# Moving 32 x 32 squares through HBM on GpSimd's queue, in a five-sweep graph kernel

**Profiler page.** How to read it: one execution, slowest core, us unless ns; L and a number is a source line. 1 busy time by engine, 2 the same in 40 slices (tenths; PEclk the granted TensorE clock), 3 DMA queues, 4 the chain that set the end, 5 groups by cost and what they waited for, 6 DMA issues and landing times.

```text
span 968.1 us, 13116 instructions
## 1 busy us (share of the span) xinstructions
PE 949.5 (98%) x4164; PEld 756.8 (78%) x4164; DVE 694.7 (72%) x856; ACT 499.3 (52%) x620; POOL 32.6 (3%) x43
## 2 busy tenths in 40 slices
PE   7999999999999899999999999999999999999998
PEld 3466778888887688888887888888788888888887
DVE  5999989998986555555575665555766555588996
ACT  1266566656555354443454443444444443567884
POOL 0111011010110000000000000000000000000000
PEclk9999999999999899999999999999999999999999
DMA  9998989887775556764755755765476664869993
GB/s 342 407 370 313 344 311 353 288 326 242 239 231 164 167 188 227 246 224 125 288 190 166 282 200 190 282 225 180 160 277 227 244 220 128 285 215 315 403 409 112
DMA packets 112401, 244.61 MB, mean 253 GB/s; under 512 B 49232, under 2 KB 53840, under 8 KB 112336
## 3 DMA queue, kind: packets, MB, share of 16 engines
q1 hardware_dynamic: 104544, 227.39, 67.0%
q0 software_dynamic: 3520, 14.16, 4.0%
q10 hardware_dynamic: 4272, 2.23, 0.8%
HBM read 236.91 MB, written 2.10 MB: 247 GB/s over the span
## 4 chain that ended last, share of the span: by engine, by line
PE 90%; SPq 3%; DMA 3%; DVE 1%; ACT 1%; issue 1%; ACTq 0%; DVEq 0%
PE p_cur L918 17%; PE p_cur L920 16%; PE p_cur L919 16%; PE p_next L918 10%; PE p_next L920 10%; PE p_next L919 10%; PE p_cur L903 5%; SPq L366 3%; DMA raw<-a_pieces 2%; PE p_first L1001 1%; PE p_rows L956 1%; PE p_turn L990 1%; PE p_deg L967 1%; DMA nat<-nat 1%; PE p_cur L941 1%
## 5 line engine op out<-in xcount | busy, mean ns | idle before, releaser
L623 DVE TENSOR_TENSOR a_lo<-raw,a_hi 128x1024 fp32r<-128x1024 f32 x377 | 457.0, 1235 | 188.7 <-ACT a_hi L455 181.9
L455 ACT ACTIVATE a_hi<-raw 128x1024 fp32r<-128x1024 f32 x377 | 386.9, 1054 | 269.3 <-PE p_next L920 246.3
L918 PE MATMUL p_cur<-a_hi,v_hi 128*128 128x512 f32 x740 | 295.2, 399 | 0.4 <-issue 0.4
L920 PE MATMUL p_cur<-a_hi,v_lo 128*128 128x512 f32 x740 | 289.2, 391 | 0.0
L919 PE MATMUL p_cur<-a_lo,v_hi 128*128 128x512 f32 x740 | 288.7, 390 | 0.0
L918 PE MATMUL p_next<-a_hi,v_hi 128*128 128x512 f32 x448 | 178.8, 399 | 6.2 <-DVE v_lo L720 6.2
L920 PE MATMUL p_next<-a_hi,v_lo 128*128 128x512 f32 x448 | 175.1, 391 | 0.0
L919 PE MATMUL p_next<-a_lo,v_hi 128*128 128x512 f32 x448 | 174.9, 390 | 0.0
L918 PEld LDWEIGHTS p_cur<-a_hi,v_hi 128*128 128x128 f32 x740 | 139.3, 188 | 32.1 <-issue 3.6
L919 PEld LDWEIGHTS p_cur<-a_lo,v_hi 128*128 128x128 f32 x740 | 139.3, 188 | 31.1 <-issue 2.6
L920 PEld LDWEIGHTS p_cur<-a_hi,v_lo 128*128 128x128 f32 x740 | 139.1, 188 | 29.6
(11 more groups left out here) (127 smaller groups left out, 399.4 us busy)
## 6 DMA issues: line engine op xcount, KB each, us to landing
raw<-a_pieces SPq DMA_DIRECT2D x415, 512.0 KB, 5.6
nodes<-a_nodes POOLq DMA_DIRECT2D x12, 512.0 KB, 5.7
nodes<-a_nodes POOLq DMA_DIRECT2D x8, 640.0 KB, 7.1
nat<-nat SPq DMA_DIRECT2D x288, 16.0 KB, 1.9
vt<-x_t SPq DMA_DIRECT2D x8, 256.0 KB, 6.2
yt<-x_nat SPq DMA_DIRECT2D x7, 256.0 KB, 10.7
out<-nat ACTq DMA_DIRECT2D x7, 256.0 KB, 9.3
nodes<-a_nodes POOLq DMA_DIRECT2D x4, 384.0 KB, 6.2
```

Of the source, the lines that this page charges most:

```text
L455: nc.scalar.activation(a_hi[:, slot(i), :], raw[:, i % RAW_SLOTS, :], ACT.Copy).then_inc(hi_ready, 1)
L623: nc.vector.tensor_tensor(a_lo[:, slot(i), :], raw[:, i % RAW_SLOTS, :], a_hi[:, slot(i), :].bitcast(F32), ALU.subtract).then_inc(lo_ready, 1)
L918: nc.tensor.matmul(bank[:], vh, hi, start=starts and t == 0, stop=False)
L920: ins = nc.tensor.matmul(bank[:], vl, hi, start=False, stop=ends and t == PT - 1)
```

**Old kernel.**

- median of 3 runs: 967.31 us (966.94 to 967.55)
- profiled execution: 970.31 us, its span 968.1 us
- PE busy: 949.5 us, 98% of the span
- DVE busy: 694.7 us, 72%
- ACT busy: 499.3 us, 52%
- POOL busy: 32.6 us, 3%
- TensorE's waits for `v_lo`, L720: 4 times, 6.2 us, the longest 3.8 us
- granted TensorE clock over the span: 0.996
- moves of squares, L366: 288 issues of 16 KB, 0.60 us each on SyncE
- VectorE's turn of the squares, L855: 0.63 to 0.72 us a row
- one DMA issue on GpSimd, L428: 0.54 us

**Computes.**

```python
# layer 0
A1 = a * A;  diagonal(A1) += 1 - a
h = relu((A1 / A1.sum(axis=1)) @ x @ W.T + b)
x = layernorm(x + h)
# layer 1: Chebyshev terms, K = 5
t0, t1 = x, A @ x
for _ in range(2, 5):
    tn = 2.0 * (A @ t[-1]) - t[-2]
y = sum(coeff[k] * (t[k] @ theta[k]) for k in range(5))
out = layernorm(x + y)
```

**Modification.** The squares of a queued row go to a scratch tensor in HBM, `bounce`, by one DMA of 256 KB, and come back by four DMAs of 64 KB, all on GpSimd's queue, which waits in between for the first to have landed. The squares are laid out by column of squares, so that each of the four transfers fills 32 partitions. Rows 3 to 6 of the first sweep become queued rows too, with stages of their own: VectorE turns their squares, and ScalarE copies what lands to `yt`, where TensorE's four transposes stood before. VectorE's and ScalarE's split of a landed row reads and writes through the permuted view `by_square`.

```diff
-    return NB <= g < (SWEEPS - 1) * NB and 1 <= g % NB <= NB - 2
+    return g < (SWEEPS - 1) * NB and (1 if g >= NB else 3) <= g % NB <= NB - 2
...
+                if by_queue(g):
+                    stages = CLOSING_QUEUED
...
+CLOSING_QUEUED = [(0, "deg"), (4, "w"), (6, "dev"), (7, "rstd"), (11, "norm"), (13, "turn"), (20, "land"), (21, "first")]
...
-        squares, tiles = nat[:, 0, :], nat[:, 1, :]
+        def squares(g):
+            return nat[:, (g + 1) % 2 if g < NB else 0, :]
+
+        def tiles(g):
+            return nat[:, g % 2 if g < NB else 1, :]
+
         SQ = 32
+        NSQ = P // SQ
+
+        def by_square(ap):
+
+            return ap.rearrange("p (t c e) -> p c t e", t=MT, c=NSQ)
+
+        def wait_landed(eng, k):
+            eng.wait_ge(landed, 16 * NSQ * k)
...
-            def move_squares(g):
-
-                k = queue_at[g]
-                sp.wait_ge(squares_turned, k + 1)
-                if k == 0:
-                    sp.wait_ge(turned, turned_due[NB])
-                else:
-                    sp.wait_ge(v_lo_ready, queue_rows[k - 1] + 1)
-                for p in range(P // SQ):
-                    for c in range(P // SQ):
-                        sp.dma_start(
-                            tiles[c * SQ:(c + 1) * SQ, :].rearrange("i (t f) -> i t f", t=MT)[:, :, p * SQ:(p + 1) * SQ],
-                            squares[p * SQ:(p + 1) * SQ, :].rearrange("i (t n) -> i t n", t=MT)[:, :, c * SQ:(c + 1) * SQ],
-                        ).then_inc(landed, 16)
-
             for i, pc in enumerate(pieces):
-                for g in queue_rows:
-                    if i == steps[g]["last"] + RAW_SLOTS + AHEAD + 1:
-                        move_squares(g)
...
+            def move_squares(g):
+
+                k = queue_at[g]
+                pool.wait_ge(squares_turned, k + 1)
+                if g >= NB and queue_rows[k - 1] < NB:
+                    pool.wait_ge(turned, turned_due[NB])
+                    pool.wait_ge(vt_copied, NB)
+                elif k > 0:
+                    pool.wait_ge(v_lo_ready, queue_rows[k - 1] + 1)
+                pool.dma_start(bounce, squares(g)).then_inc(bounced, 16)
+                pool.wait_ge(bounced, 16 * (k + 1))
+                for c in range(NSQ):
+                    pool.dma_start(
+                        tiles(g)[c * SQ:(c + 1) * SQ, :].rearrange("n (b e) -> n b e", b=NSQ),
+                        bounce.rearrange("(b n) (c e) -> c n b e", b=NSQ, c=NSQ)[c],
+                    ).then_inc(landed, 16)
...
+                if g >= 1 and g - 1 in queue_at:
+                    move_squares(g - 1)
                 pool.wait_ge(summed, in_sum[sum_last[g]])
                 if g >= 1:
                     pool.wait_ge(deg_done, g)
                 nc.gpsimd.tensor_tensor(half_sum[:], col_sum[:, 0:BLK], col_sum[:, BLK:PW],
                                         ALU.add).then_inc(halved, 1)
+            for g in queue_rows:
+                if g >= NB:
+                    move_squares(g)
...
+                elif kind == "land" and s == 0:
+                    wait_landed(act, queue_at[g] + 1)
+                    nc.scalar.activation(by_square(yt[:, col(n)]), tiles(g).rearrange("p (c t e) -> p c t e", t=MT, c=NSQ),
+                                         ACT.Copy).then_inc(vt_copied, 1)
+                elif kind == "turn" and s == 0 and g not in queue_at:
                     act.wait_ge(turned, turned_due[g])
                     nc.scalar.copy(yt[:, col(n)], p_turn[:]).then_inc(vt_copied, 1)
                 elif kind == "first":
                     act.wait_ge(first_done, g + 1)
                     nc.scalar.activation(v_hi[:, 1, col(n)], p_first[:], ACT.Copy).then_inc(v_hi_ready, 1)
                 elif kind == "land":
-                    act.wait_ge(landed, 16 * (P // SQ) ** 2 * (queue_at[g] + 1))
-                    nc.scalar.activation(v_hi[:, (s + 1) % 2, col(n)], tiles, ACT.Copy).then_inc(v_hi_ready, 1)
+                    wait_landed(act, queue_at[g] + 1)
+                    nc.scalar.activation(by_square(v_hi[:, (s + 1) % 2, col(n)]),
+                                         tiles(g).rearrange("p (c t e) -> p c t e", t=MT, c=NSQ),
+                                         ACT.Copy).then_inc(v_hi_ready, 1)
...
-                if g >= 2:
-                    dve.wait_ge(turned, g - 1)
+                if g - 1 in queue_at:
+                    wait_landed(dve, queue_at[g - 1] + 1)
+                if g - 2 in queue_at:
+                    dve.wait_ge(vt_copied, g - 1)
+                elif g >= 2:
+                    dve.wait_ge(turned, turned_due[g - 2])
...
+                if g in queue_at and s >= 1:
+                    high = by_square(v_hi[:, (s + 1) % 2, col(n)])
+                    nc.vector.tensor_tensor(by_square(v_lo[:, (s + 1) % 2, col(n)]),
+                                            tiles(g).rearrange("p (c t e) -> p c t e", t=MT, c=NSQ),
+                                            high.bitcast(F32), ALU.subtract).then_inc(v_lo_ready, 1)
+                    return
...
-                    dve.wait_ge(joined, g + 1)
-                    if k == 0:
-                        dve.wait_ge(turned, turned_due[NB])
+                    if s == 0:
+                        dve.wait_ge(nat_ready, MT * (g + 1))
+                        if g - 1 in queue_at:
+                            dve.wait_ge(vt_copied, g)
+                        else:
+                            dve.wait_ge(turned, turned_due[g - 1])
+                        src = nat[:, g % 2, :]
                     else:
-                        dve.wait_ge(landed, 16 * (P // SQ) ** 2 * k)
-                    nc.vector.transpose(squares, vt[:, s % 2, col(n)]).then_inc(squares_turned, 1)
-                elif kind in ("first", "land") or kind == "turn" and g >= NB:
+                        dve.wait_ge(joined, g + 1)
+                        if queue_rows[k - 1] < NB:
+                            dve.wait_ge(turned, turned_due[NB])
+                            dve.wait_ge(vt_copied, NB)
+                        else:
+                            wait_landed(dve, k)
+                        src = vt[:, s % 2, col(n)]
+                    nc.vector.transpose(squares(g).rearrange("p (c t e) -> p c t e", t=MT, c=NSQ),
+                                        by_square(src)).then_inc(squares_turned, 1)
...
+    bounce = nc.dram_tensor("bounce", (P, BLK), F32, kind="Internal").ap()
```

More of the change, by code:

```diff
@@ L168, with graph_layers @@
 ]
+CLOSING_QUEUED = [(0, "deg"), (4, "w"), (6, "dev"), (7, "rstd"), (11, "norm"), (13, "turn"), (20, "land"), (21, "first")]
 CLOSING_FIRST = [(0, "deg"), (4, "w"), (6, "dev"), (7, "rstd"), (9, "norm"), (12, "turn"), (14, "first")]
 CLOSING_LAST = [(0, "deg"), (1, "w"), (1, "dev"), (1, "rstd"), (1, "norm"), (4, "turn"), (5, "first")]
-def graph_layers(nc, a_pieces, a_nodes, x_nat, x_t, alpha, w_t, b, theta, out):
+def graph_layers(nc, a_pieces, a_nodes, x_nat, x_t, alpha, w_t, b, theta, out, bounce):
     pieces, steps = plan_pieces()
@@ L301, in graph_layers @@
         stored = [sem(f"stored{q}") for q in range(2)]
-        squares_turned, landed = sem("squares_turned"), sem("landed")
+        squares_turned, bounced, landed = sem("squares_turned"), sem("bounced"), sem("landed")
         term_hi, term_lo, term_used = sem("term_hi"), sem("term_lo"), sem("term_used")
@@ L568, in _ @@
                     act.dma_start(out[n], nat[:, q % 2, :].rearrange("p (t f) -> p t f", t=MT)).then_inc(stored[q % 2], 16)
-                elif kind == "turn" and s == 0:
+                elif kind == "land" and s == 0:
[3 more added lines that the diff above has]
+                elif kind == "turn" and s == 0 and g not in queue_at:
                     act.wait_ge(turned, turned_due[g])
@@ L718, in split_v_lo @@
                 dve.wait_ge(v_hi_ready, g + 1)
-                src = p_first[:] if s == 0 else tiles if g in queue_at else p_turn[:]
+                if g in queue_at and s >= 1:
[4 more added lines that the diff above has]
+                    return
+                src = p_first[:] if s == 0 else p_turn[:]
                 nc.vector.tensor_tensor(v_lo[:, (s + 1) % 2, col(n)], src,
@@ L849, in _ @@
                     k, s, n = queue_at[g], steps[g]["s"], steps[g]["n"]
-                    dve.wait_ge(joined, g + 1)
-                    if k == 0:
-                        dve.wait_ge(turned, turned_due[NB])
-                    else:
-                        dve.wait_ge(landed, 16 * (P // SQ) ** 2 * k)
-                    nc.vector.transpose(squares, vt[:, s % 2, col(n)]).then_inc(squares_turned, 1)
-                elif kind in ("first", "land") or kind == "turn" and g >= NB:
+                    if s == 0:
[5 more added lines that the diff above has]
+                        src = nat[:, g % 2, :]
+                    else:
+                        dve.wait_ge(joined, g + 1)
[7 more added lines that the diff above has]
```

(5 more changed lines are left out.)

**Effect.** The kernel now needs 4.7% more time.

The changed kernel takes 1012.97 us (1011.74 to 1019.87), where the kernel before took 967.43 us beside it: a ratio of 1.047 (95% interval 1.0443 to 1.0497), 4.7% slower. The profiled execution took 1012.48 us, its span 1010.5 us, against 968.1 us: 42.4 us to account for.

The account below looks back on a forecast made before the run. The prediction took TensorE to set the time. Gains of 5.5 us (wait at the second sweep's first queued row), 0.7 us (other v_lo waits) and 1.8 us (turns) sum to 8.0 us, 967.3 to 959.3 us; it predicted 959.5 us, between 956 and 965.5.

Parts of the forecast that it names:

- The four turns leave TensorE, 1.8 us gained, and the rest is hidden: First sweep, four rows: their turns leave TensorE, at most 0.60 us each, some overlapped, counted as 1.8 us gained.
- the sign: Whole kernel: the change was expected to make it faster, chance 0.78; within 0.2% 0.12, slower 0.10.
- The strongest way to the other side: First sweep: squares queue behind GpSimd's slice loads, holding TensorE some 3 us in each of four rows; about 975 us; slower 0.10.
- A landing takes 3 us, 9 us for the whole trip in the middle sweeps: Queued rows: 2.7 us of issuing and two landings of 3 us, 9 us in all, so v_lo comes some 4 us earlier.
- The forecast gain of 6.2 us in the middle sweeps: Waits for v_lo: 5.5 us from the second sweep's first queued row, 0.7 us from the other three waits.
- The 288 issues that leave SyncE were already off the path: SyncE's 288 issues were off the path except for the wait at the second sweep's first queued row; no separate gain counted.
- A long wait of TensorE costs half clock behind it: Second sweep's first queued row: a wait of about 4.0 us, then 2.7 us of half clock, 6.7 us together.
- VectorE's four extra transposes are hidden: First sweep: VectorE gets four transposes of 0.7 us, hidden while TensorE is the limit.

**Why the prediction was wrong.**

**The main cause.** Four rows of the first sweep were moved from TensorE's own transposes, 0.45 us of its time each, to a trip through HBM that takes 13 to 20 us from VectorE's turn to ScalarE's copy. TensorE needs the row 5.4 to 9.7 us after the turn. It waited 38.3 us in four waits of 8.4 to 11.4 us, and came back at half clock from each, 8.4 us more: 46.7 us, more than the whole loss of 42.4 us between the two traces; the turns saved and shorter waits in the middle sweeps gave some 5 us back. With these four rows given back to TensorE the kernel took 970.5 us, 1.0023 of the kernel before, where the change took 1.047.

**Why the trip is that long.** Three runs part it, each built on the one before it; the first two were run once. With the slice loads that feed the node degrees issued by ScalarE and not by GpSimd, the write was issued 0.3 us after the turn in every row, and the waits fell from 38.3 to 29.2 us. With SyncE made to hold the loads of `raw` (the pieces of `A` that TensorE's products are made from) on top of that, they fell to 11.8 us (983.3 us in all). With the landing planned three places later as well (a place is one use of a piece, six matmuls), they fell to 3.6 us (975.2 us, ratio 1.0074). So in this order the largest part, 17 of the 38 us, is the sharing of the way with the 512 KB loads of `raw`; the order on GpSimd's queue and the few places make 9 and 8 us more. The parts depend on the order in which they are taken away: the three places alone, in the changed kernel, took 11.9 us off the waits. In the middle sweeps the same write led to its reads 2.6 us after its issue with the DMA engines busy to 0.31 of the time, and 5.1 us after it at 0.86. The Trainium skill's page "DMA: Bandwidth & Descriptors", section "Queues, rings and completion order", says that each DMA engine takes turns between the queues that have work for it, a packet at a time. The two times above fit that; the turn-taking itself no run here shows. Whether the engines or the memory behind them were what was short stays open.

**Point by point.**

- *The four turns leave TensorE, 1.8 us gained, and the rest is hidden.* This step failed, and with it the sign. The 1.8 us came by the trace's count (four turns of 0.45 us), but the sum put the landing of these rows at nothing, and TensorE waited 38.3 us for it. The places between the turn and the landing were never turned into time: a place is six matmuls of 0.227 us, 1.36 us, and eight places from the turn to `p_first`, the product that needs the row, are some 11 us by the plan; VectorE's turn ended later than its place, and 5.4 to 9.7 us were left. A trip of 9 us, the prediction's own estimate, does not fit into that either in three of the four rows.
- *The strongest way to the other side: the squares queue behind the slice loads in a crowded memory, land late, and hold TensorE 3 us in each of four rows, about 975 us.* The mechanism was the right one, and slower was given a chance of 0.10. Its size was off: 8.4 to 11.4 us a row, and 1013 us. Nothing in the profile before supported 3 us; its 6.2 us for a transfer of 256 KB under load, taken twice over, gives 12 us of landing alone.
- *A landing takes 3 us, 9 us for the whole trip in the middle sweeps.* The medians of 3.6 us for the write and 3.4 us for the reads were not far off, but the sweep borders, where TensorE needs the row soonest, were the worst places: 4.8 and 6.5 us at one of them. In the kernel with the middle sweeps alone the wait at the first border did shrink, from 3.8 to 1.2 us with full clock behind it; at the other two it grew from 0.8 and 0.7 to 2.1 and 3.7 us, the last with half clock. The forecast gain of 6.2 us in the middle sweeps came out as 2.3 us of loss (970.50 against 968.22 us).
- *The 288 issues that leave SyncE were already off the path.* This is the step behind that miss. While SyncE issued the squares it could not issue loads of `raw`, and at the three borders the DMA engines were busy to only 0.16 to 0.19 during the some 11 us of the move; in that quiet a square landed in 1.9 us. The change took the issues away and with them the quiet (0.79 to 0.86 in the same stretches). With a wait put in their place, so that SyncE again holds `raw` until the row has landed, the kernel with the middle sweeps alone took 962.16 us, 0.9927 of the kernel before (0.9910 to 0.9943). That is a gain of 7.3 us where the prediction had counted 6.2 us for these sweeps: the landing it counted on was to be had, but only with the hold. The 64 KB reads of this kernel landed in 2.2 us (median), 3.5 us without the hold. The Trainium skill's page "DMA: Bandwidth & Descriptors", section "Anatomy of one DMA — SWDGE (gpsimd) path", gives a DMA issued by GpSimd a fixed cost of about 2.0 us besides its bytes; the 2.2 us agree.
- *A long wait of TensorE costs half clock behind it.* Right for the long waits, and it was the second term of the loss: 1.5 to 2.6 us behind each of the four.
- *VectorE's four extra transposes are hidden.* Nothing speaks against it: VectorE's busy time is 695.3 us, 694.7 before, and the four take 0.70 to 0.71 us each.

What stays open: 0.9 us of the 5.7 us by which the first sweep still ends late in the best of the runs with all four rows queued. A first sweep with the slice loads out of the trip's way altogether was not tried, nor one kernel with `raw` held in the first and the middle sweeps alike.

**What to carry to other kernels.**

A small transfer that an engine waits for should be priced with the traffic that will be beside it, not with the landing that it has now: ask what keeps the DMA engines quiet today, and whether the change takes that away. An issue that blocks its queue can be a useful throttle, and here a wait in its place kept the throttle at no cost that the trace shows. Before work is moved to a longer way, turn the places it is given into microseconds at the rate of the engine that will wait, and compare them with the whole trip, the order on the issuing engine included.

**What the runs showed of the hardware.**

A wait added to SyncE, which issues the loads of `raw`, made the kernel 1.0% faster: holding back 512 KB loads for the length of a trip cost nothing later in the middle sweeps, where TensorE's only waits were two for rows at the first border, 1.0 and 1.1 us, and none for a piece of `A`.

The length of a wait alone did not settle the granted clock behind it. TensorE came back at 1.2 GHz behind waits of 3.7 us and more for a row. Behind waits of 2.1 us (middle sweeps through HBM) and 2.6 us (the change) it kept 2.4 GHz, and behind one of 2.0 us (with the places put later) it came back at 1.2 GHz. With `raw` held in the first sweep, one trace has both: 1.2 GHz behind a border wait of 2.19 us, 2.4 GHz behind one of 2.22 us. A border wait of 2 us may thus cost 2 us or nearly 4 (1.98 us, then eight matmuls of 0.44 us where 0.23 us is the full rate).
